# Score products on half of the array's rows, with swapped heads in the second pass, and a causal mask added by identity products

## What was changed

Each score product now runs on the 48 (first pass) or 50 (second pass) rows of its own head, with one stack of queries per batch instead of two and without zeros. The second pass takes the heads of a pair in swapped order, so that a second-pass product and the first-pass product after it lie on different halves of the rows. In the causal attentions the mask of the diagonal block is no longer added by VectorE: a product of the identity with a bfloat16 mask adds it to the last 128 columns in the bank, and the maximum is a plain reduction. One memset of VectorE and one of GpSimd over the query stacks are left out.

```diff
-    SHIFT_ROW = 64 + KROWS
+    SROWS = KROWS + 2
...
-        mask_q = sb("mask_q", [P, S])
+        mask_q = sb("mask_q", [P, P], BF16)
...
-        stacks = sb("stacks", [P, 6, PAIRS, S], BF16)
-        Qs = [[stacks[:, 2 * n + a] for a in range(2)] for n in range(2)]
-        Ks = [stacks[:, 4 + n] for n in range(2)]
+        stacks = sb("stacks", [P, 4, PAIRS, S], BF16)
+        Qs = [stacks[:, n] for n in range(2)]
+        Ks = [stacks[:, 2 + n] for n in range(2)]
...
+        def second_head(n):
+
+            return n ^ 1
...
-                    act.activation(probs(ph, step)[:, n, :], bank_k(ph, u)[:, 0:w], ACT.Exp, scale=SCALE).then_inc(s["exp_done"], 1)
+                    act.activation(probs(ph, step)[:, second_head(n), :], bank_k(ph, u)[:, 0:w], ACT.Exp, scale=SCALE).then_inc(s["exp_done"], 1)
...
-            link(pool.memset(stacks[:, 2:4], 0.0))
...
-            link(dve.memset(stacks[:, 0:2], 0.0))
...
-                    if ph.causal:
-
-                        dve.sem_inc(s_own_dve, 1)
-                        dve.tensor_tensor_reduce(bank_q(ph, v)[:, 0:w], bank_q(ph, v)[:, 0:w], mask_q[:, S - w:S], 1.0, NEG,
-                                                 ALU.add, ALU.max, row_max[:, at:at + 1]).then_inc(s["max_done"], 1)
-                    else:
-                        dve.tensor_reduce(row_max[:, at:at + 1], bank_q(ph, v)[:, 0:w], AX_X, ALU.max)\
-                            .then_inc(s["max_done"], 1)
+                    dve.tensor_reduce(row_max[:, at:at + 1], bank_q(ph, v)[:, 0:w], AX_X, ALU.max)\
+                        .then_inc(s["max_done"], 1)
...
+                    at = 64 * (h % 2)
...
-                    pe.matmul(bank_q(ph, v)[:, 0:w], Qs[q][h % 2][0:SHIFT_ROW, h // 2, c * P:(c + 1) * P],
-                              Ks[q][0:SHIFT_ROW, h // 2, 0:w], start=True, stop=True).then_inc(s["scores_q"], 1)
+                    ins = pe.matmul(bank_q(ph, v)[:, 0:w], Qs[q][at:at + KROWS, h // 2, c * P:(c + 1) * P],
+                                    Ks[q][at:at + KROWS, h // 2, 0:w], start=True, stop=not ph.causal)
+                    if ph.causal:
+                        ins = pe.matmul(bank_q(ph, v)[:, w - P:w], identb[:, :], mask_q[:, :], start=False, stop=True)
+                    ins.then_inc(s["scores_q"], 1)
...
-                    u, h = step * HG + n, g * HG + n
+                    u, h = step * HG + n, g * HG + second_head(n)
...
+                    at = 64 * (h % 2)
...
-                    pe.matmul(bank_k(ph, u)[:, 0:S - lo], Ks[q][:, h // 2, c * P:(c + 1) * P],
-                              Qs[q][h % 2][:, h // 2, lo:S], start=True, stop=True).then_inc(s["scores_k"], 1)
+                    pe.matmul(bank_k(ph, u)[:, 0:S - lo], Ks[q][at:at + SROWS, h // 2, c * P:(c + 1) * P],
+                              Qs[q][at:at + SROWS, h // 2, lo:S], start=True, stop=True).then_inc(s["scores_k"], 1)
```

More of the change, by code:

```diff
@@ L222, in adaln_block @@
         LATE_LOADS = 16 * (1 + 2 * L + 6)
-        DVE_SILU = 2 * len(Vt) + 2 + 3
+        DVE_SILU = 2 * len(Vt) + 1 + 3
         DVE_CONDT = DVE_SILU + 4
@@ L399, in stack @@
                 for a in range(2):
-                    sp.dma_start(dst[a][64 * a:64 * a + KROWS, :, :],
+                    sp.dma_start(dst[64 * a:64 * a + KROWS, :, :],
                                  dram[a].rearrange("r (d p) n -> (r d) p n", d=HD)).then_inc(done, 16)
@@ L415, in stack_k @@
             def stack_k(ph, b, q):
-                stack(ph, b, [Ks[q]] * 2, k_dram, ph.s["k_spilled"], ph.s["k_stacked"])
+                stack(ph, b, Ks[q], k_dram, ph.s["k_spilled"], ph.s["k_stacked"])
             def shift_rows(ph, b, q, g):
@@ L422, in shift_rows @@
                 for n in range(HG):
-                    sp.dma_start(Qs[q][n % 2][SHIFT_ROW:SHIFT_ROW + 2, 2 * g + n // 2, :], shift[g % 2][n::HG, :]).then_inc(rows_shifted(ph, g), 16)
+                    at = 64 * (n % 2) + KROWS
+                    sp.dma_start(Qs[q][at:at + 2, 2 * g + n // 2, :], shift[g % 2][n::HG, :]).then_inc(rows_shifted(ph, g), 16)
             def attention(ph):
@@ L524, in _ @@
             select(identb[:, :], [[-1, P]], ALU.not_equal, 1.0, 0, 1)
-            select(mask_q[:, S - P:S], [[-1, P]], ALU.is_ge, NEG, 0, 1)
+            select(mask_q[:, :], [[-1, P]], ALU.is_ge, NEG, 0, 1)
             select(head_sel[:, 0:32].rearrange("p (j d) -> p j d", j=HG), [[-32, HG], [-1, HD]], ALU.not_equal, 1.0, 0, 1)
```

## What the kernel has to compute

```python
# outer attention (the scores; x is 8 x 512 x 128)
t = jnp.einsum('bshd,hde->bshe', xh, Wqk)
scores = jnp.einsum('bshe,bthe->bhst', t, xh) / jnp.sqrt(jnp.asarray(d, x.dtype))
attn = jax.nn.softmax(scores, axis=-1)
...
# the attention of each of the two layers
att = jnp.einsum('bhqd,bhkd->bhqk', q, k) * hd ** (-0.5)
causal = jnp.tril(jnp.ones((T, T), bool))
att = jnp.where(causal, att, -jnp.inf)
att = jax.nn.softmax(att, axis=-1)
y = jnp.einsum('bhqk,bhkd->bhqd', att, v).transpose(0, 2, 1, 3).reshape(Bb, T, C)
...
for l in range(L):
    x = x + _attn(_ln(x, ln1_w[l], ln1_b[l]), wq[l], wk[l], wv[l], wo[l], bq[l], bk[l], bv[l], bo[l])
    h = _ln(x, ln2_w[l], ln2_b[l])
    moe = _token_moe if l % 2 == 0 else _seq_moe
    x = x + moe(h, gate_w[l], gate_b[l], e_w1[l], e_b1[l], e_w2[l], e_b2[l])
```

## The kernel as it stood

| | |
|---|---|
| Time, median of three runs | 1951.0 us (1947.7 to 1956.54) |
| Span of the profiled execution | 1947.4 us |
| PE busy | 1786.4 us (92%) |
| VectorE busy | 1200.1 us (62%) |
| ScalarE busy | 1039.2 us (53%) |
| GpSimd busy | 562.3 us (29%) |
| Chain that ended last | PE 79%, DVE 6%, issue 5%, DMA 4% |
| Of it by line | L1449 14%, L1464 14%, L1438 11% (second pass, weighing, first pass) |
| First-pass products, L1438 | 1536, 336 ns mean |
| Second-pass products, L1449 | 1536, 334 ns mean |
| Masked maxima, L1051 | 1024, 510 ns mean |
| Plain maxima, L1054 | 512, 681 ns mean |
| VectorE's memsets of stacks at the start | L975 and L976, 3.47 us each |

### Its profile

How to read it: one execution, slowest core, us unless ns; L and a number is a source line. 1 busy time by engine, 2 the same in 40 slices (tenths; PEclk the granted TensorE clock), 3 DMA queues, 4 the chain that set the end, 5 groups by cost and what they waited for, 6 DMA issues and landing times.

```text
span 1947.4 us, 39726 instructions
## 1 busy us (share of the span) xinstructions
PE 1786.4 (92%) x11407; PEld 947.6 (49%) x11407; DVE 1200.1 (62%) x4108; ACT 1039.2 (53%) x2143; POOL 562.3 (29%) x654
## 2 busy tenths in 40 slices
PE   4899999999879999997999999999989999996798
PEld 2233333333334444443677777777734444443476
DVE  4888888888378888884222222222288898883334
ACT  1366666666636666765333433334346666664332
POOL 5112232213144445532100000000335455522022
PEclk9899999999979999999999999999989999997799
DMA  3821223331133333330000000000333333320232
GB/s 90 197 51 35 63 52 66 66 66 33 35 66 67 68 66 66 67 67 2 1 1 1 0 0 0 0 0 0 65 67 67 67 66 78 72 51 1 77 104 58
DMA packets 74538, 97.40 MB, mean 50 GB/s; under 512 B 11296, under 2 KB 65023, under 8 KB 69759
## 3 DMA queue, kind: packets, MB, share of 16 engines
q1 hardware_dynamic: 73726, 93.39, 21.6%
q0 software_dynamic: 640, 2.10, 0.4%
HBM read 54.79 MB, written 39.85 MB: 49 GB/s over the span
## 4 chain that ended last, share of the span: by engine, by line
PE 79%; DVE 6%; issue 5%; DMA 4%; SPq 3%; ACT 2%; POOL 1%; DVEq 0%; ACTq 0%; POOLq 0%
PE bank L1557 14%; PE bank L1564 14%; PE bank L1449 14%; PE bank L1464 14%; PE bank L1438 11%; PE bank L1405 4%; PE bank L1354 2%; DVE row_max L1054 2%; DMA stacks<-shift 1%; SPq L392 1%; PE bank L1425 1%; ACT work L788 1%; PE bank L1383 1%; DMA k_parts_dram<-k_parts 1%; PE bank L1369 1%
## 5 line engine op out<-in xcount | busy, mean ns | idle before, releaser
L788 ACT ACTIVATE work<-bank 128x512 f32<-128x512 f32 (+3 forms) x1536 | 675.0, 492 | 406.7 <-PE bank L1449 391.8
L1438 PE MATMUL bank<-stacks 112*128 112x512 bf16 (+3 forms) x1536 | 496.5, 336 | 42.9 <-DVE row_max L1051 15.0
L1051 DVE CUSTOM_DVE_ANT_0 bank<-bank,mask_q 128x512 f32<-128x512 f32 (+3 forms) x1024 | 479.7, 510 | 86.8 <-PE bank L1438 73.8
L1449 PE MATMUL bank<-stacks 128*128 128x512 bf16 (+3 forms) x1536 | 491.7, 334 | 36.9 <-ACT work L788 21.0
L1054 DVE TENSOR_REDUCE row_max<-bank 128x1 f32<-128x512 f32 x512 | 326.5, 681 | 76.1 <-PE bank L1438 73.1
L1449 PEld LDWEIGHTS bank<-stacks 128*128 128x128 bf16 x1536 | 152.5, 102 | 401.5 <-ACT work L788 305.5
L1464 PE MATMUL bank<-work,Vt 128*32 128x512 f32 (+3 forms) x3072 | 329.2, 500 | 7.1 <-ACT av_sb L794 3.0
L903 ACT ACTIVATE work<-bank,cols 128x512 f32<-128x512 f32 x256 | 176.0, 687 | 286.6 <-PE bank L1557 282.8
L1564 PEld LDWEIGHTS bank<-w_sb,work 128*128 128x128 f32 x2560 | 296.1, 192 | 26.5 <-issue 25.4
L1564 PE MATMUL bank<-w_sb,work 128*128 128x128 f32 x2560 | 299.3, 275 | 0.0
L1224 DVE SCALAR_TENSOR_TENSOR yr<-bank,combine,yr 128x128 f32 (+1 forms) x256 | 72.1, 344 | 343.9 <-PE bank L1564 343.9
(11 more groups left out here) (186 smaller groups left out, 1386.7 us busy)
## 6 DMA issues: line engine op xcount, KB each, us to landing
stacks<-q_parts_dram SPq DMA_DIRECT2D x48, 384.0 KB, 6.0
stacks<-k_parts_dram SPq DMA_DIRECT2D x48, 384.0 KB, 5.5
q_parts_dram<-q_parts SPq DMA_DIRECT2D x48, 192.0 KB, 2.8
w_sb<-in_L_ffn_e_w_dram SPq DMA_DIRECT2D x32, 256.0 KB, 3.0
q_parts_dram<-q_parts SPq DMA_DIRECT2D x48, 128.0 KB, 2.8
stacks<-shift SPq DMA_DIRECT2D x384, 2.0 KB
k_parts_dram<-k_parts SPq DMA_DIRECT2D x32, 192.0 KB, 5.2
k_parts_dram<-k_parts SPq DMA_DIRECT2D x32, 128.0 KB, 4.7
```

The costliest lines, as they stand in the source:

```text
L788: act.activation(probs(ph, step)[:, n, :], bank_k(ph, u)[:, 0:w], ACT.Exp, scale=SCALE).then_inc(s["exp_done"], 1)
L1051: dve.tensor_tensor_reduce(bank_q(ph, v)[:, 0:w], bank_q(ph, v)[:, 0:w], mask_q[:, S - w:S], 1.0, NEG, ALU.add, ALU.max, row_max[:, at:at ...
L1438: pe.matmul(bank_q(ph, v)[:, 0:w], Qs[q][h % 2][0:SHIFT_ROW, h // 2, c * P:(c + 1) * P], Ks[q][0:SHIFT_ROW, h // 2, 0:w], start=True, stop ...
L1449: pe.matmul(bank_k(ph, u)[:, 0:S - lo], Ks[q][:, h // 2, c * P:(c + 1) * P], Qs[q][h % 2][:, h // 2, lo:S], start=True, stop=True).then_in ...
```

## A guess before measuring

It took TensorE's in-order score products, waiting in turn for ScalarE's exponentials and VectorE's maxima, to bound the attention stages. Gains of 32 + 24 + 4 = 60 us gave 1951 - 60 = 1891 us, range 1840 to 1950.

## On the chip

The kernel now needs 6.5% more time.

The kernel became slower: the ratio of its time to that of before is 1.065, 95% interval 1.060 to 1.070, and the profiled execution spans 2070.3 us against 1947.4. The median of all four timed runs is 2096.8 us; two of them were disturbed, like one of 2021.4 us in the last experiment, and are left out of the ratios, the other two took 2072.0 and 2084.2 us.

What follows compares the result with a forecast made beforehand.

Steps and rivals of the forecast that it cites:

- The outer attention: Outer stretch: paired half-row products overlap until VectorE binds at about 93% busy, 360 to 327 us, 9%; 32 us gained.
- 4 for the memset: Start of the chain: one memset of 3.47 us leaves it, 4 us gained with its gap.
- The causal attentions: Two causal stages: pairs gain 4 x 0.13 us a step, 1024 mask products cost 0.06 us each; 12 us gained per stage.
- the way to slower: Attention units: halves don't overlap, or half/full changes drain TensorE, two 0.09 us drains per unit; about 2000 us, slower 0.12.
- VectorE's relief: Causal attentions: masked maximum goes from 0.65 to 0.61 us, 41 us of VectorE work gone, about half on the path.
- the 60 us of gains: Whole kernel: 32 us outer attention, 24 both causal attentions, 4 memset, taken from 1951 us.

Runs made afterwards that it cites:

- the last experiment: Changed kernel with the causal mask back on VectorE and each causal first-pass product issued twice; 1976.0, 1987.9 and 1999.4 us, ratio 1.020 against the kernel before.

## Afterwards

### Why the prediction was wrong

It forecast 1891 us, 3% faster; the kernel became 6.5% slower (2072.0 and 2084.2 us). The loss has two causes, both in the causal attentions. The mask products use the full array and stand between score products on half of it, and each change from one to the other costs 0.10 us. And the granted clock falls to 1.2 GHz for about 435 us of the span (58 of them at the start, at no cost), where it was about 125, because score products that run two at once leave TensorE with less to do. The first is shown in two ways: with the mask products moved to the same half of the rows as the scores, twice as many of them, the kernel took 1965 us, and with everything on full rows, mask products too, the 0.10 us gaps were not there. The second is shown where no mask product is: with the mask put back on VectorE and the halves kept the kernel took 2040 us at a mean clock of 0.858, and useless repeated products on halves then brought it to 1976 to 1999 us at 0.921 to 0.933. For the changed kernel itself it is carried over from there.

**The outer attention: right in the pairs and nearly in the size, not in what binds.** The step was that two products on different halves run at once and that VectorE, about 93% busy, then binds, 9% less per batch. Measured: pairs start within 0.01 us of each other, a batch went from 57.5 to about 53 us (8%), and the start to the last outer projection is 30.1 us shorter, where 32 and 4 for the memset were forecast. The first score product starts 4.9 us earlier, in line with the 4. But VectorE is 89% busy in whole batches, and TensorE waits 19.7 us in four of them for ScalarE's exponentials and 3.0 us for VectorE's maxima, so VectorE alone does not bind.

**The causal attentions: the step that failed.** The prediction gave 12 us of gain to each: 0.52 us a step from pairs, against mask products at 0.06 us. Over 256 steps and 1024 mask products that would be 133 less 61 us; why only 24 of the 72 were taken it does not say. It priced the mask product by its 128 columns alone and left the changes between half and full array out of the sum, though it named them as the way to slower. With them a unit of a causal step (one second-pass, one first-pass and one mask product) takes 0.49 us instead of 0.44 at 512 columns and 0.32 instead of 0.12 at 128, and a causal batch at the full clock 48.2 us instead of 43.9. Over 16 batches that is about 69 us. The Trainium skill, in "TensorEngine Tiling (Array Packing)", Key Properties, states that changing the tiling mode drains the engine; the trace agrees, with 0.32 us ahead of the mask product where 0.22 is usual. With all score and mask products on full rows, by contrast, the mask product cost its 0.06 us, and the kernel took 1968 us.

**VectorE's relief: somewhat too large, and not on the path.** The step was 41 us less of its work, half of it gained, from a masked maximum that takes 0.65 us start to start. That was one pair; the pair before it in the same timeline starts 0.61 us apart (645.04 to 645.65), as plain maxima do. By its mean length the plain maximum is 27 ns shorter at 512 columns (680 against 707), 39 at 384, 30 at 256 and 16 at 128, 29 us over 1024, and with the mask product alone, on full rows, VectorE's busy time was 37 us less. None of it was gained: VectorE's idle time ahead of the maxima grew from 162.9 to 256.5 us in the changed kernel, and the mask product alone made the kernel 0.95% slower (interval 0.8 to 1.1%).

**The way to slower that the prediction named: its mechanism was right, the clock was missing.** It said that each change between half and full array drains TensorE, two drains of 0.09 us per unit, and forecast about 2000 us for that. The drains measured 0.10 us each, but the kernel took 72 to 84 us more than the 2000. The 2000 is not spelled out either: 1024 units with 0.18 us are 184 us, and less the 60 us of gains they would end at 2075, which would have met the measured time by luck: at the full clock the causal batches lost only the 69 us. What the prediction missed is the clock, which none of its steps named. The causal attentions and the stretch between them lost 71.4 + 29.5 + 53.0 = 154 us; less the 69 above, about 85 us are left, which is an estimate for the clock: batches with part of their time at 1.2 GHz took 54.2 to 61.3 us and those without 48.2. A second way to it gives nearly the same. In the kernel with halves and no mask product, the last batch of the first causal attention lost 7.7 us to 25.4 us more at the half clock, 0.3 us each; the changed kernel has some 260 us more of it in these stretches, which makes about 80. The Trainium skill, in "TensorE: Matmul & The Clock Gate", Part 1, says that a hardware monitor sets the clock by how busy the engine has been; the run that became faster by useless products agrees. In the kernel with halves and no mask product the 1.2 GHz level came for 23.9 us at a time, in one batch after the other.

**What stays open.** The repeated products added both time in which TensorE streams and work of its cells, so the runs do not tell which of the two holds the clock. The busy count does not tell it: the kernel before kept the full clock from 895 to 905 us with TensorE busy 4.09 and 4.01 of 5 us on full rows, and the one with halves and no mask product lost it after 4.28. Nor was it shown how much of the lost clock in the changed kernel itself is due to the drains and how much to the pairs: without mask products the clock was lower (0.858), without the drains higher (0.936), and both kernels differ from the changed one in more than that. In the changed kernel TensorE counts as busy 4.7 to 5.0 of 5 us ahead of several falls, and two others (at 675.0 and 1620.5 us, 10.2 us each) follow a stop in which TensorE was idle for 3 us; before, the stops at those places were of 1.82 and 1.52 us, and the clock stayed. A kernel with halves in the outer attention alone was not run; by the starts of the projections it has up to 30.1 us to gain, which is an estimate.

### What to carry to other kernels

Products on half of the rows do run two at once, and where TensorE's order is what binds and another engine has room they are worth taking, as in the outer attention (57.5 to 53 us a batch). Keep all products of such a stretch on halves of the same size: one full-array product between the pairs took back more than the pairs gave, even where it is only 128 columns. And before making TensorE faster in a stretch that another engine nearly binds already, look at the row of the granted clock: with less to do it may be given half the clock, and then the stretch is slower than before.

### What the runs showed of the hardware that was not expected

- Work without use can pay: 1024 repeated products took the time from 2036 to 2061 us down to 1976 to 1999, with a mean clock of 0.921 to 0.933 instead of 0.854 to 0.871.
- A full-array product costs 0.20 us more between half-array products than between full ones (0.17 and 0.32 us around it, against 0.06 and 0.22).
- A pair on two halves starts within 0.01 us and takes as long as one product, at 512 as at 128 columns (0.39 and 0.23 us in the record).
